# Block order from tables, pooled PSUM banks and sums copied out by ScalarE in a six-sweep graph kernel

## The edit

- The order of blocks comes from tables whose entries may belong to the next sweep (`ahead`). Sweep 0 starts with rows 0 and 1 in turns, column by column; before, row 0 was walked in full first. Three diagonal blocks (two in later sweeps, nine before the last one) of the next sweep stand in the last part of a sweep. A table `PRODUCTS` gives TensorE's order; the steps keep their own.
- The last blocks of row 7 of a sweep are walked twice: first for this sweep (`FIRST`), then for the next (`SECOND`).
- All sums, `x @ W` rows and weight products take a bank from a pool of eight by a static list. A sum begun early stays in its bank until it is finished; `part` and `e_acc` are gone.
- ScalarE alone copies finished sums; before, VectorE did for sweeps 1 to 5.
- Seven blocks of the last sweep are "whole", with the operand kept in fp32 in `deg_part`.
- Every engine's epilogue pieces are placed by tables, in eighths of a step. `RAW` is 6 instead of 7, `SPLIT` 9 instead of 7. The loads of x go out on the queue of adj, one in four steps; GpSimd adds the residual of sweep 1; degree sums, statistics and norms have two buffers each; the norm of the last sweep is applied by ScalarE.

```diff
-    SPLIT = 7
-    F_BANKS = 4
+    RAW = 6
+    SPLIT = 9
+    BANKS = 8
...
+    ONE, BOTH, FIRST, SECOND, WHOLE = range(5)
     FIRST_ORDER = (
-        [(i, q, False) for i in range(3) for q in range(8)]
...
+        [(0, i, q, WHOLE) for q in range(7) for i in (0, 1)]
+        + [(0, 0, 7, WHOLE)] + [(0, 2, q, WHOLE) for q in range(5)] + [(0, 1, 7, WHOLE)]
+        + [(0, 2, 5, WHOLE), (0, 3, 3, WHOLE), (0, 2, 6, WHOLE), (0, 3, 4, WHOLE), (0, 3, 5, WHOLE), (0, 2, 7, WHOLE)]
+        + [(0, 3, 0, BOTH), (0, 3, 6, WHOLE), (0, 3, 1, BOTH), (0, 4, 4, WHOLE), (0, 4, 0, BOTH), (0, 3, 7, WHOLE),
+           (0, 3, 2, BOTH), (0, 4, 5, WHOLE), (0, 4, 1, BOTH), (0, 4, 6, WHOLE), (0, 4, 2, BOTH), (0, 5, 5, WHOLE),
+           (0, 5, 0, BOTH), (0, 4, 7, WHOLE), (0, 4, 3, BOTH)]
+        + [(0, 5, 1, BOTH), (0, 5, 6, WHOLE), (0, 5, 2, BOTH), (0, 5, 3, BOTH),
+           (0, 5, 7, WHOLE), (0, 5, 4, BOTH)]
+        + [(0, 6, 6, WHOLE), (0, 6, 0, BOTH), (0, 6, 1, BOTH), (0, 6, 2, BOTH), (0, 6, 7, WHOLE), (0, 6, 3, BOTH),
+           (0, 6, 4, BOTH), (0, 6, 5, BOTH)]
+        + [(0, 7, q, BOTH) for q in range(5)]
+        + [(0, 7, q, FIRST) for q in range(5, 7)] + [(0, 7, 7, WHOLE)] + [(0, 7, q, SECOND) for q in range(5, 7)]
+        + [(1, 2, 2, ONE), (1, 3, 3, ONE), (1, 4, 4, ONE)]
     )
     NEXT_ORDER = (
-        [(1, 1, False), (2, 1, False), (2, 2, False), (3, 3, False), (0, 0, False), (1, 0, False), (4, 4, False),
-         (2, 0, False), (5, 5, False), (5, 6, False)]
-        + [(3, q, True) for q in range(3)] + [(5, 7, False)]
-        + [(4, q, True) for q in range(4)] + [(6, 6, False)]
...
-        + [(7, q, True) for q in range(7)]
+        [(0, 1, 1, ONE), (0, 2, 1, ONE), (0, 0, 0, ONE), (0, 5, 5, ONE), (0, 1, 0, ONE), (0, 5, 6, ONE),
+         (0, 2, 0, ONE), (0, 5, 7, ONE), (0, 4, 4, ONE)]
+        + [(0, 3, 0, BOTH), (0, 4, 0, BOTH), (0, 3, 1, BOTH), (0, 4, 1, BOTH), (0, 3, 2, BOTH), (0, 6, 6, ONE),
+           (0, 4, 2, BOTH), (0, 5, 0, BOTH), (0, 5, 1, BOTH), (0, 4, 3, BOTH), (0, 6, 7, ONE), (0, 5, 2, BOTH),
+           (0, 5, 3, BOTH), (0, 6, 0, BOTH), (0, 6, 1, BOTH), (0, 5, 4, BOTH), (0, 6, 2, BOTH), (0, 6, 3, BOTH),
+           (0, 7, 7, ONE), (0, 6, 4, BOTH), (0, 6, 5, BOTH)]
     )
-
-    def order(p):
-        if p == 0:
-            return FIRST_ORDER
-        return [(i, q, e and p < LAST) for i, q, e in NEXT_ORDER]
+    TAIL_ORDER = (
+        [(0, 7, 0, BOTH), (0, 7, 1, BOTH), (1, 2, 2, ONE), (0, 7, 2, BOTH), (1, 3, 3, ONE)]
+        + [(0, 7, q, FIRST) for q in range(3, 7)] + [(0, 7, q, SECOND) for q in range(3, 7)]
+    )
+    LAST_TAIL_ORDER = (
+        [(1, 7, 7, ONE), (0, 7, 0, BOTH), (1, 3, 3, ONE), (1, 7, 6, ONE), (0, 7, 1, BOTH), (1, 2, 2, ONE),
+         (1, 4, 3, ONE), (0, 7, 2, BOTH), (1, 7, 5, ONE), (1, 3, 2, ONE), (1, 4, 4, ONE), (1, 4, 2, ONE)]
+        + [(0, 7, q, FIRST) for q in range(3, 7)] + [(0, 7, q, SECOND) for q in range(3, 7)]
+    )
+    LAST_ORDER = (
+        [(0, 1, 1, ONE), (0, 2, 1, ONE), (0, 3, 1, WHOLE), (0, 5, 5, ONE), (0, 0, 0, ONE), (0, 5, 6, ONE),
+         (0, 5, 7, ONE), (0, 1, 0, ONE), (0, 4, 1, WHOLE), (0, 5, 2, ONE), (0, 2, 0, ONE), (0, 5, 1, WHOLE),
+         (0, 5, 3, ONE), (0, 3, 0, ONE), (0, 5, 4, ONE), (0, 4, 0, ONE), (0, 6, 6, ONE), (0, 6, 1, WHOLE),
+         (0, 6, 7, ONE), (0, 5, 0, ONE), (0, 6, 3, ONE), (0, 6, 2, WHOLE), (0, 6, 4, ONE), (0, 7, 0, ONE),
+         (0, 6, 5, ONE), (0, 6, 0, ONE), (0, 7, 2, WHOLE), (0, 7, 3, ONE), (0, 7, 1, WHOLE), (0, 7, 4, ONE)]
+    )
+
+    KEPT = [CHUNKS - 1 - q for q in (1, 2)]
+    ORDERS = [FIRST_ORDER] + 3 * [NEXT_ORDER + TAIL_ORDER] + [NEXT_ORDER + LAST_TAIL_ORDER, LAST_ORDER]
...
-    STEPS = [(p, i, q, h, e, p == 0 and not e) for p in range(PASSES) for i, q, e in order(p) for h in range(2)]
+
+    STEPS = []
+    PRODUCTS = []
+    for s in range(PASSES):
+        for ahead, i, q, kind in ORDERS[s]:
+            p = s + ahead
+            if kind == SECOND:
+                g = STEPS.index((p, chunk(p, i), chunk(p, q), 0, False))
+                PRODUCTS += [(g, 1), (g + 1, 1)]
+                continue
+            if (p, chunk(p, i), chunk(p, q)) in [step[:3] for step in STEPS]:
+                continue
+            g = len(STEPS)
+            whole = kind == WHOLE
+            STEPS += [(p, chunk(p, i), chunk(p, q), h, whole) for h in range(2)]
+            PRODUCTS += [(g, 0), (g + 1, 0)]
+            if kind == BOTH:
+                PRODUCTS += [(g, 1), (g + 1, 1)]
     TOTAL = len(STEPS)
...
+    WEIGHT_AT = [
+        31, 43, 55, 75, 99, 119, 147, 175, 192, 196, 199, 219, 237, 259, 277, 303, 317, 321, 325, 347, 365, 387,
...
+    SUM_AT = [
+        431, 435, 470, 574, 710, 798, 950, 1062, 1174, 1206, 1238, 1342, 1422, 1518, 1598, 1694, 1790, 1822,
...
+    for at in range(WEIGHT_AT[-1] + 1):
+        free += [(b, user) for until, b, user in held if until <= at]
+        held = [h for h in held if h[0] > at]
+        users = [("rows", m) for m in range(CHUNKS) if ROWS_AT[m] == at]
+        users += [("z", m) for m in range(PASSES * CHUNKS) if (DEGREES_AT + WEIGHT_AT[CHUNKS:])[m] == at]
+        users += [("sum", FINISH_NO[key]) for key in SUM_OF[at:at + 1] if BEGUN[key] == at]
+        for user in users:
+            BANK[user], BEFORE[user] = free.pop(0)
+            kind, m = user
+            until = {"rows": at + 4, "z": WEIGHT_AT[m] + 4, "sum": ENDED[FINISH[m]] + 3}[kind]
+            held.append((until, BANK[user], user))
...
-        part = sb("part", [P, N])
...
-        deg_part = sb("deg_part", [P, TW])
+
+        deg_part = sb("deg_part", [P, 2, TW])
...
-        f_acc = pb("f_acc", [P, F_BANKS, CW])
-        e_acc = pb("e_acc", [P, CW])
-        z_rows = pb("z_rows", [P, 2, CW])
-        p_deg = pb("p_deg", [P, CW])
...
+        def kept(k):
+            return deg_part[:, 0, KEPT.index(k) * CW:(KEPT.index(k) + 1) * CW]
+
+        def hidden(c):
+
+            return kept(c) if c in KEPT else t_x[:]
...
+            def load_x(k):
+                sp.dma_start(cols(x_rows, k), cols(x_blocks, k)).then_inc(x_loaded[k], 16)
+
+            for g, (p, r, k, h, whole) in enumerate(STEPS):
+                if g % 4 == 0 and g // 4 < CHUNKS:
+                    load_x(g // 4)
...
+            def take(user):
+
+                if BEFORE[user] is not None:
+                    kind, m = BEFORE[user]
+                    if kind == "rows":
+                        pe.wait_ge(rows_out, m + 1)
+                    elif kind == "sum":
+                        pe.wait_ge(agg_out, m + 1)
+                    elif m < CHUNKS:
+                        pe.wait_ge(y_ready, BPC * (m + 1))
                     else:
...
+            def whole_step(at, g, k, h):
+                bank, first, ends = begin(at)
+                if SUM_OF[at][0] == 0:
                     pe.wait_ge(x_loaded[k], 16)
-                    wait_raw(pe, g)
-                    for b in range(BPT):
-                        j = k * BPC + h * BPT + b
-                        last = nc.tensor.matmul(bank, x_rows[:, j * P:(j + 1) * P],
-                                                raw[:, g % RAW, b * CW:(b + 1) * CW],
-                                                start=first and b == 0, stop=last_step and b == BPT - 1)
-                    last.then_inc(f_done, 1)
-                    return
+                    rows = cols(x_rows, k)
+                else:
+                    pe.wait_ge(op_ready, op_no(LAST, k) + 1)
+                    rows = kept(k)
...
+            for at in range(WEIGHT_AT[-1] + 1):
+                if at in DEGREES_AT:
+                    degrees(DEGREES_AT.index(at))
+                if at in WEIGHT_AT:
+                    times_weight(WEIGHT_AT.index(at))
+                if at in ROWS_AT:
+                    if at == ROWS_AT[0]:
                         pe.wait_ge(ones_ready, 1)
                         pe.wait_ge(w_loaded, 16 * len(WEIGHTS))
-                    if p == 0 and v % CHUNKS == 3:
-                        rows_of_x(v // CHUNKS)
-                    if FINISHED_AT[p * CHUNKS + i] == g + 1:
-                        due = p * CHUNKS + i
-                    if e:
-                        for h in range(2):
-                            early(g + h, p, i, q, h)
-                        if due is not None:
-                            times_weight(due)
-                            due = None
-                    g += 2
-            times_weight(due)
...
+            def sum_out(m):
+
+                key = FINISH[m]
+                act.wait_ge(f_done, F_COUNT[m])
+                if m > 1:
+                    act.wait_ge(z_done, m - 1)
+                nc.scalar.copy(t_agg[:, m % 2, :], acc[:, BANK["sum", m], :]).then_inc(agg_out, 1)
...
-            def sum_out(n):
-                act.wait_ge(f_done, FINISHED_AT[n] + 1)
-                if n > 1:
-                    act.wait_ge(z_done, n - 1)
-                nc.scalar.copy(t_agg[:, n % 2, :], f_acc[:, n % F_BANKS, :]).then_inc(agg0_out, 1)
...
```

(218 more changed lines are left out.)

310 lines of the change are left out of this document (108 added, 202 removed), and 11 rows, old and new, of tables (BIAS_AT, NORM_AT, SCALE_AT, SUM_AT).

## The computation

```python
x = _layernorm(x + (x @ W_self + (adj @ x / deg) @ W_neigh))        # x 4096x128, adj 4096x4096, fp32
x = _layernorm(x + relu(adj @ (x @ L1_kernel) + L1_bias))
h = relu(adj @ (x @ W1) + b1)
h = relu(adj @ (h @ W2) + b2)
x = _layernorm(x + h)
h = silu((adj @ x) @ L3_W + L3_b)
h = silu((adj @ h) @ L3_W + L3_b)
out = _layernorm(x + h)
```

## The kernel as it stood

| what | value |
|---|---|
| median of three runs | 1212.03 us |
| profiled execution, its own time / span | 1212.07 us / 1210.2 us |
| TensorE (PE) busy | 1151.7 us, 95% |
| VectorE (DVE) busy | 851.2 us, 70% |
| ScalarE (ACT) busy | 517.1 us, 43% |
| mean granted TensorE clock | 0.982 |
| chain that ended last | PE 81%, DVE 10%, issue 3%, POOL 2%, DMA 2% |
| split of a step: `adj_hi` on ACT / `adj_lo` on DVE | 1049 ns / 1220 ns each, 440 times |
| bytes loaded by the adj queue | 271.61 MB, 64.3% of the DMA engines' span |

### One profiled run, no edit

One profiled execution on the slowest core, in us unless ns is written; L12 is line 12 of the kernel. 1 busy time (PEld: TensorE's weight loads), 2 busy tenths in 40 slices (PEclk: granted clock), 3 DMA queues, 4 the chain that ended last, 5 costly groups with the idle time before them and its releaser, 6 DMA issues.

```text
span 1210.2 us, 13704 instructions
## 1 busy us (share of the span) xinstructions
PE 1151.7 (95%) x4964; PEld 899.1 (74%) x4964; DVE 851.2 (70%) x1177; ACT 517.1 (43%) x579; POOL 60.5 (5%) x40
## 2 busy tenths in 40 slices
PE   4999999999969999999999989999999999998996
PEld 1445666677858888878888877888887888886775
DVE  3878886978798666496555488665677554578996
ACT  0112333335535444464444355444356443455563
POOL 0000000000010000000000010100000000001100
PEclk8999999999989999999999998999999999999998
DMA  8888665555666655677666566566668656667893
GB/s 292 281 288 288 237 235 195 198 214 212 227 221 225 226 206 180 225 271 271 205 206 200 188 241 242 193 208 209 217 224 289 211 205 205 214 239 244 324 336 143
DMA packets 82626, 279.44 MB, mean 231 GB/s; under 512 B 8832, under 2 KB 14208, under 8 KB 82560
## 3 DMA queue, kind: packets, MB, share of 16 engines
q1 hardware_dynamic: 74592, 271.61, 64.3%
q10 hardware_dynamic: 7968, 6.95, 1.8%
HBM read 276.43 MB, written 2.10 MB: 230 GB/s over the span
## 4 chain that ended last, share of the span: by engine, by line
PE 81%; DVE 10%; issue 3%; POOL 2%; DMA 2%; ACT 1%; ACTq 1%; POOLq 0%; DVEq 0%
PE f_acc L285 13%; PE f_acc L286 13%; PE f_acc L290 12%; PE f_acc L274 11%; PE e_acc L309 9%; PE e_acc L307 9%; PE e_acc L308 9%; DVE adj_lo L615 5%; PE z_rows L346 3%; POOL rstd L631 2%; DMA x_rows<-x_blocks 1%; ACT adj_hi L483 1%; DVE stats L514 1%; DVE t_y L555 1%; DVE t_x L583 1%
## 5 line engine op out<-in xcount | busy, mean ns | idle before, releaser
L615 DVE TENSOR_TENSOR adj_lo<-raw,adj_hi 128x1024 fp32r<-128x1024 f32 x440 | 527.5, 1220 | 235.3 <-ACT adj_hi L483 229.3
L483 ACT CAST adj_hi<-raw 128x1024 fp32r<-128x1024 f32 x440 | 447.4, 1049 | 354.1 <-PE e_acc L309 215.7
L285 PE MATMUL f_acc<-adj_hi,op_hi 128*128 128x512 f32 x880 | 352.9, 401 | 0.0
L286 PE MATMUL f_acc<-adj_hi,op_lo 128*128 128x512 f32 x880 | 344.9, 392 | 0.0
L290 PE MATMUL f_acc<-adj_lo,op_hi 128*128 128x512 f32 x880 | 273.4, 392 | 2.8 <-DVE adj_lo L615 2.8
L290 PEld LDWEIGHTS f_acc<-adj_lo,op_hi 128*128 128x128 f32 x880 | 165.1, 189 | 41.9 <-DVE adj_lo L615 7.5
L307 PE MATMUL e_acc<-adj_hi,op_hi 128*128 128x512 f32 x500 | 194.8, 390 | 0.0
L308 PE MATMUL e_acc<-adj_hi,op_lo 128*128 128x512 f32 x500 | 194.5, 389 | 0.0
L309 PE MATMUL e_acc<-adj_lo,op_hi 128*128 128x512 f32 x500 | 194.5, 389 | 0.0
L285 PEld LDWEIGHTS f_acc<-adj_hi,op_hi 128*128 128x128 f32 x880 | 166.6, 189 | 36.3 <-issue 3.3
L286 PEld LDWEIGHTS f_acc<-adj_hi,op_lo 128*128 128x128 f32 x880 | 166.6, 189 | 35.4 <-issue 2.4
(11 more groups left out here) (50 smaller groups left out, 331.9 us busy)
## 6 DMA issues: line engine op xcount, KB each, us to landing
raw<-adj_tiles SPq DMA_DIRECT2D x518, 512.0 KB, 4.5
x_rows<-x_blocks ACTq DMA_DIRECT2D x8, 256.0 KB, 14.0
xt<-x_t ACTq DMA_DIRECT2D x8, 256.0 KB, 4.6
out<-t_x ACTq DMA_DIRECT2D x8, 256.0 KB, 2.5
w<-W ACTq DMA_DIRECT2D x2, 64.0 KB, 12.5
b<-b ACTq DMA_DIRECT2D x2, 64.0 KB, 15.0
w_res<-W_self ACTq DMA_DIRECT2D x1, 64.0 KB, 9.6
w_neigh<-W_neigh ACTq DMA_DIRECT2D x1, 64.0 KB, 10.1
```

Of the source, the lines that this page charges most:

```text
L285: nc.tensor.matmul(bank, op_block(op_hi, p, j), a_hi, start=first and b == 0, stop=False)
L286: nc.tensor.matmul(bank, op_block(op_lo, p, j), a_hi, start=False, stop=False)
L483: nc.scalar.copy(adj_hi[:, s % SPLIT, :], raw[:, g % RAW, :]).then_inc(hi_ready, 1)
L615: nc.vector.tensor_tensor(adj_lo[:, s % SPLIT, :], raw[:, g % RAW, :], adj_hi[:, s % SPLIT, :].bitcast(fp32), ALU.subtract).then_inc(lo_re ...
```

## A guess before measuring

TensorE was taken to bound the kernel nearly everywhere, leaving idle time and clock to win: 9 + 22 + 8 - 6 = 33, plus some 3 us, so 1212 - 36 = 1176 us, 8 in 10 between 1162 and 1194.

## Timing with the edit

The edit saved 3.5% of the run time.

The changed kernel takes 1168.3 us (median of 4 runs, 1166.82 to 1171.16), the kernel before 1211.15 us in the same series (1208.84 to 1212.1). The ratio is 0.9652, 95% interval 0.9628 to 0.9676: 43 us faster. The profiled execution of the changed kernel has a span of 1164.6 us, 45.6 us less than before, at a mean granted clock of 0.996 instead of 0.982.

The account below looks back on a forecast made before the run.

Parts of the forecast that it names:

- TensorE is the bound: Nearly everywhere in the kernel: TensorE sets the time, products and loads stay the same, only 58 us idle and clock winnable.
- 36 + 6 = 42 us: Whole kernel: forecast net gain of 36 us, with the 6 us charged for seven whole blocks added back.
- At the start it had 9 us: First 40 us: alternating two rows and putting x first on the queue should return about 9 us of idle and clock.
- At the turns it had 22 us: Turns of sweeps: covering most waits, with some 5 us of smaller gaps and the clock, should return about 22 us.
- The three small gaps up to 340 us had 3 us: First sweep: small gaps should give some 3 us.
- A split step costs 1.36 us, not 1.28: Mid-sweep on TensorE: 94 matmuls in 20 us, 213 ns each, so a split step of six was put at 1.28 us.
- the price of the whole blocks: Last sweep: seven whole blocks, 14 steps, cost 0.43 us more each, 6 us against the gain.
- Blocks of the next sweep, the second walk and copies on ScalarE should cover most of the turns.: Turns of sweeps: these three should cover most of TensorE's waits, part of a gain of about 22 us.
- one of three helpers: Turns of sweeps: copies on ScalarE, beside next-sweep blocks and row 7's second walk, against 25.3 us of waits for VectorE's copies.
- Bad placement makes new waits: Slower side: ScalarE's copies ahead of splits, 6 raw buffers, 8 us or more wait per sweep; about 1218 us, slower 0.04.
- The last sweep: 8 us won, 6 us paid for seven whole blocks: Last sweep: moved and whole blocks relieve VectorE and DMA, about 8 us won; whole blocks cost 6 us.
- The end stays: Very end: the chain of norm and store, 9 us, remains.

## Afterwards

### Why the prediction was right

The forecast was 1176 us, between 1162 and 1194; measured were 1168.3 us. The direction, the places and the range held; the gain was 43 us and not 36, and one of the named causes did nothing that can be told. Differences to the changed kernel below are taken from the ratios to the kernel before in the same series, which ran 2 to 3 us faster in the later ones.

**Main cause.** The kernel became faster above all because TensorE no longer stands still where one sweep ends and the next begins, where its operand is the result of the last rows, and because its clock no longer falls behind such gaps. Before, the first four turns cost 18.7 us of idle time, with the granted clock at 0.76 and 0.83 in two of the windows; now they cost 1.2 us at 1.00. That is 17.5 of the 36.9 us of idle time that went; the start gave 9.6 us, the last sweep 7.5 us, small gaps 3.0 us. Two parts of the change hold the turns together. With the last blocks of a sweep walked once again, and the epilogue of the last row placed as it used to be at all turns but the first, the kernel took 1183.07 us, 17 us more, and idled 11.0 us at these turns; with only VectorE copying the sums again it took 1186.77 us, 19 us more, and idled 13.4 us there. The two losses are not to be added: each undoing leaves the other part in place, and they meet at the same turns. How much of the 17 us another placement would bring back is not shown: at the first turn, 4.0 of the 11.0 us, the placement had not been moved.

**TensorE is the bound, and only its idle time and clock are to be won.** Right. Of 45.6 us between the two profiled spans, 36.9 are idle time. The remaining 8.7 us are busy time, and since whole blocks added about 5 us of work, the clock gave back about 14 us (an estimate from these two).

**The clock was priced too low.** This is the term that was mis-sized. The forecast put gaps and clock together at 36 + 6 = 42 us; the sum that came, by the profiled spans, is 45.6 + 5 = about 51 us. At the start it had 9 us; there 9.6 us of idle time went and the window at 0.76 of the full clock besides (20 us, so up to 4.8 us). At the turns it had 22 us; 17.5 us of idle time and up to 8.2 us of low clock went (0.24 and 0.17 of 20 us). The three small gaps up to 340 us had 3 us; they were 3.0 us idle and two windows at 0.91. The run with the last blocks walked once and the epilogue placed as before shows it from the other side: 9.7 us more idle time came with 7.1 us more busy time for the same products.

In the run with VectorE's copies, after a wait of 9.83 us for a sum, matmuls of 128x512 follow each other every 0.43 us, and every 0.23 us before the wait and again from 346.2 us on. The granted clock is 0.50 from 341.8 to 346.1 us and 1.00 before the wait and behind: the lower and the higher of the engine's levels, 1.2 and 2.4 GHz. The Trainium skill, "TensorE: Matmul & The Clock Gate", section "What's actually happening", has the rule behind it: "the default state is throttled, and activity releases the throttle". The trace agrees: 0.50 after the wait, 1.00 once the matmuls had run again. The windows (busy PE, PEld, DVE, ACT, POOL, PE clock, DMA share, GB/s):

```profile
320.00:331.60 11.60, 11.60 (x61) 9.81 (x59) 10.71 (x26) 8.01 (x9) 3.92 (x2) 1.00 0.76 274
341.80:346.10 4.30, 4.30 (x14) 3.81 (x15) 2.16 (x6) 1.05 (x1) 0.00 (x0) 0.50 0.59 219
346.20:360.00 13.80, 13.80 (x62) 11.41 (x61) 13.50 (x19) 5.80 (x6) 3.33 (x2) 1.00 0.66 229
```

**A split step costs 1.36 us, not 1.28.** The forecast took 94 matmuls in 20 us as 213 ns each. But eight of those 94 are the short ones of a weight product, which together are busy for 1.05 us. The kernel before, the short ones in such a window, and the same matmul in two steps that follow each other:

```profile
400.00:420.00 20.00, 1.05 (x8) 1.05 (x8) 1.00 0.52 168
```

```profile
1196.75 0.39 PE L285 MATMUL f_acc<-adj_hi,op_hi 128*128 128x512 f32 x1
...
1198.11 0.39 PE L285 MATMUL f_acc<-adj_hi,op_hi 128*128 128x512 f32 x1
```

Six matmuls take 1.36 us, 0.227 us each. This touches one term of the sum, the price of the whole blocks: about 5 us and not 6.

**"Blocks of the next sweep, the second walk and copies on ScalarE should cover most of the turns."** Right for the last two, as far as the runs show, and wrong for the first. With the two or three diagonal blocks put back behind the turns, the kernel took 1168.79 us against 1168.3 us, no difference that can be told. They move work from one side of a turn to the other; the second walk holds back 8 products of about 1.36 us (4 at the first turn) that need nothing new, and with it TensorE idled at most 0.9 us in a window of these turns.

**The copies.** The forecast treated them as one of three helpers. The run in which VectorE copies the sums of sweeps 1 to 5 again shows what they do. A copy takes 0.69 us there and 0.59 us on ScalarE, which explains nothing; but in the same step of the tables VectorE comes to it at 341.0 us and ScalarE at 330.8 us, in traces that run alike up to there, because VectorE is behind with splits and statistics. It is as late in the changed kernel, where it comes to the next thing in its order, the bias of this row, at 340.6 us, and TensorE does not wait for that. In the run with VectorE's copies TensorE waited 9.8 us for this one copy. The Trainium skill, "PSUM — Partial Sum Buffer", section "Engine vs sequencer instructions", calls the queues of both engines strict FIFO. The order of these rows agrees: nothing overtakes.

**"Bad placement makes new waits", the way to the slower side.** It did not come about in the change, but it is real: with the last blocks walked once and the tables left alone the kernel took 1201.9 us, 34 us more. A copy placed 2.75 steps behind the row's last step held ScalarE for 17.9 us instead of 9.8, and loads and splits behind it. That placement suits only the order for which it was made.

**The last sweep: 8 us won, 6 us paid for seven whole blocks.** Near. From 1080 us to the last weight product, idle time went from 11.8 to 4.3 us, plus a window at 0.91 before. The matmuls of a whole step follow each other as four pieces of 0.43 us, 1.72 us a step against 1.36, so 14 steps cost 5 us. They are probably worth it: with all blocks split the kernel took 1171.62 us, VectorE was at 18.9 of 20 us in one window, and TensorE idled 7.2 us more; but the intervals of the two kernels overlap at their ends. What the nine blocks moved ahead of this sweep gave was not measured by itself.

**The end stays.** Right in kind: from the last weight product on, 8.9 us before and 9.6 us after.

Open is how the gain at the start divides. With rows 0, 1 and 2 walked one after the other and most of x loaded behind the weights, as before the change, the kernel took 1183.53 us, 16 us more, but 6.0 us of idle time in it come from a copy that did not move with the rows. Between the two traces the start gave 9.6 us of idle time and up to 4.8 us of clock. Open too is what the pooled PSUM banks, the second buffers, the larger number of split buffers and GpSimd's residual give: none of them was put back alone.

### What to carry to other kernels

Where a stage needs the last result of the one before, keep back work that needs nothing new (here a second use of blocks that are in SBUF already) and walk the rows that the next stage waits for first; and where the clock falls behind idle time, count more than the idle time itself. Here about 14 us of slower matmuls went with 36.9 us of idle time, and in one run 7.1 us came with 9.7 us. What the next stage waits for should stand on an engine that runs ahead, at a place that fits the order: this kernel lost 34 us with the old walk of the last blocks alone, 17 us with the old walk and the old places, and 19 us with the copies alone back on VectorE.

### What the runs showed beside that

A store can hold up an engine that has nothing to do with it. In the last sweep of the changed kernel the DMA engines are busy 98% of the time from 1120 to 1140 us, and in that window one store of 256 KB took 9.8 us to land, where the median is 4.2 us (2.5 us before the change). The next norm on ScalarE writes the same buffer and waited 4.1 us for it; the copy of the next sum stood behind that norm in ScalarE's order, and TensorE waited 1.3 us for the copy. The timeline of the changed kernel:

```profile
1139.20 1.65 ACT L526 ACTIVATE t_x<-t_y,shift,rstd 128x128 f32<-128x128 f32 x4 [4.08 <-DMA out<-t_x]
...
1141.35 0.59 ACT L492 COPY t_agg<-acc 128x512 f32<-128x512 f32 x1 [0.51 <-ACT t_x L526]
...
1141.99 1.16 PE L457 MATMUL acc<-w,t_agg 128*128 128x128 f32 x8 [1.27 <-ACT t_agg L492]
```
